# One barrier between stages, semaphores cleared inside the next stage, and two score groups of layer 0's attention issued together

## The chip, the cores and the metric

The kernel runs on all 8 cores of one Trainium2 chip, each with its own share of the work and no exchange between them. A core has five engines: TensorE (PE, and PEld for its weight loads), VectorE (DVE), ScalarE (ACT), GpSimd (POOL) and SyncE (SP, which here issues every DMA). Each engine runs its own instructions in order, and they meet through semaphores. The metric is the device time in microseconds of the slowest core; lower is better.

## What is computed

Two decoder layers on x of shape 4x512x128, each of self-attention, cross-attention and a mixture of experts, each on a layer norm and added to x:

```python
x = x + _L0_attn_ref(_layernorm(x, axis=-1), ...)                 # 16 heads of 64, 2 null keys, alibi, causal
x = x + _L0_xattn_ref(_layernorm(x, axis=-1), ctx_1024, ...)      # 8 heads of 16, 77 keys
x = x + _L0_ffn_ref(_layernorm(x, axis=-1), ...)                  # 160 experts, top 8, and a shared one
x = x + _L1_attn_ref(_layernorm(x, axis=-1), ...)                 # 16 heads of 8, causal
x = x + _L1_xattn_ref(ctx_1024, ctx_1024, _layernorm(x, axis=-1), mask, ...)   # 16 heads of 8
x = x + _L1_ffn_ref(_layernorm(x, axis=-1), ...)                  # 8 experts, top 2
```

Of layer 0's attention this is what the change touches (q and k are normalised per head, the scores carry a bias, and the softmax goes over 512 keys and two null keys):

```python
sim = jnp.einsum('bhid,bhjd->bhij', q, k) * ATTN_SCALE
sim = sim + dist[None, None] * slopes[None, :, None, None]
sim = jnp.where(causal_mask[None, None], neg, sim)
attn = jax.nn.softmax(sim, axis=-1)
out = jnp.einsum('bhij,bhjd->bhid', attn, v)
```

## The kernel before

Two cores share a batch. Both compute layer 0 for all its 512 tokens (four tiles of 128); from layer 1's attention on each core keeps two tiles. The program is six stages one after the other, in the order of the sum above, called here A0, X0, E0, A1, X1 and E1. Each stage is a block with one instruction stream per engine, written by hand in the order in which it is to run; there is no scheduler.

**Between stages** (`end_stage`, lines 104 to 108). A block ends with a barrier: every engine drains, GpSimd gathers the four others' signals and releases them. Then GpSimd alone drains again and clears the semaphores of the stage (L106), and a second barrier (L107) holds all engines until that is done, since the next stage takes the same semaphore numbers again:

```python
self.nc.clear_and_free_semaphores(self.sems)
self.nc.all_engine_barrier()
```

**How a stage starts.** All but A0 start alike. VectorE takes the statistics of the layer norm (L277, L280, L284 or L286), GpSimd raises the variance to the power -1/2 (L299), VectorE writes the normalised tiles z (L289), TensorE transposes them. Meanwhile TensorE runs dummy products on zeros (`keep_busy`, L255), a fixed number in each stage: 12 in X0, 14 in E0 and A1, 8 in X1, 9 in E1, and it takes the transposes after them. GpSimd has work of its own ahead of the power in E0 (a memset, L1454) and in A1 (four memsets, L1739); SP starts the weights' DMAs in E0 and A1. In E0, once the first gate weights have landed and ScalarE has rounded them, GpSimd forms their remainder (L1444).

**A0's main loop** goes over eight pairs g of heads. TensorE's pieces, with short names used below:

- S0, S1, S2: the scores of the next pair, `score(g + 1, n)`, L839, contracting over 64 rows, the two heads side by side. S0 is query tiles 0 and 1, S1 is tile 2 and the two null keys of tile 3, S2 the rest of tile 3. The scores of tiles 0 and 1 lie where tile 3's will, so S2 waits until VectorE has taken those of tiles 0 and 1.
- A, B, C: the transposes of the even head's probabilities, `transpose_probs(2g, n)`, L848, in 4, 3 and 3 blocks of 128x128; A', B', C' those of the odd head.
- Q and K: the transposes of later pairs' queries and keys (L810, four blocks each); V: the values of the pair before (L869).

A to C, Q and K go through a ring of three PSUM banks in the order a, b, q, c, a', b', c', k, and each waits until the piece three places earlier has been copied out. VectorE takes the scores with bias and row maximum (`score`, L716), copies b, c, a', b', c' out of PSUM (`evacuate`, L730) and inverts the row sums (`invert`, L723); ScalarE does the exponentials (L599) and the copies of a, q and k; GpSimd scales the probabilities (L485), tile by tile, after `invert`. A of the next pair waits for tile 3 of that scaling (semaphore `normalized`). In a steady pair TensorE runs S0, A, S1, B, Q, C, S2, A', V, B', C', K. For g = 0 the three score pieces come ahead of A.

Of the kernel before, what the change touches and what calls it, by code (L numbers as in the profile page):

```python
# [45 lines left out]
class Kernel:  # L46


    def __init__(self, nc, ctx, dram, out):
        self.nc, self.ctx, self.dram, self.out = nc, ctx, dram, out  # L50
        self.sems = []
        sb = self.sb
        self.ps = ctx.enter_context(nc.psum_tensor("ps", [P, 8, 512], F32))
        self.x = sb(ctx, "x_resid", [P, NT, D])
        self.xq = sb(ctx, "x_query", [P, NQ, D])
        self.ident = sb(ctx, "ident", [P, P])
        self.ident_bf = sb(ctx, "ident_bf", [P, P], BF16)
        self.mhalf = sb(ctx, "mhalf", [P, H0])
        self.nothing = sb(ctx, "nothing", [P, P], BF16)
        self.table = sb(ctx, "table_probe", [P, 1])  # L60
        self.stats = sb(ctx, "ln_stats", [P, NT, 6])
        self.mv = sb(ctx, "ln_mean_var", [P, NT, 2])
        self.ve = sb(ctx, "ln_var_eps", [P, NT])
        self.rstd = sb(ctx, "ln_rstd", [P, NT])
        self.z = sb(ctx, "ln_out", [P, NT, D])
        self.zq = sb(ctx, "ln_out_query", [P, NQ, D])
        self.var_ready = self.sem("ln_var_ready")
        self.rstd_ready = self.sem("ln_rstd_ready")
        self.ln_step = self.sem("ln_step")
        self.z_ready = self.sem("ln_z_ready")  # L70
        self.passed = self.sem("passed")
        self.stored = self.sem("out_stored")
        self.cleared = self.sem("preload_cleared")
        self.preloaded = self.sem("preloaded")
        self.dense_loaded = self.sem("dense_loaded")
        self.n_ln = 0
        self.sems = []
        self.cross = [CrossWeights(self, "x0_", HC0, False), CrossWeights(self, "x1_", H1, True)]

        self.router = sb(ctx, "f0_router", [P, NE0])  # L80
        self.expert_bias = sb(ctx, "f0_expert_bias", [P, NE0])
        self.shared_gate = sb(ctx, "f0_shared_gate", [P, IN0])
        self.shared_down = sb(ctx, "f0_shared_down", [IN0, P])

        self.qkv1 = sb(ctx, "a1_wqkv", [P, 3 * P])
        self.wo1 = sb(ctx, "a1_wo", [P, P])
        self.bo1 = sb(ctx, "a1_bo", [P, P])
        self.position = sb(ctx, "query_position", [P, NQ])

        self.gate1 = sb(ctx, "f1_gate_w", [P, NE1])  # L90
        self.bias1 = sb(ctx, "f1_bias1", [P, 2, NE1 * FF1 // P])
        self.bias2 = sb(ctx, "f1_bias2", [NE1, P])

        self.select0 = sb(ctx, "f0_select", [P, 5, P], BF16)
        self.select1 = sb(ctx, "f1_select", [3 * NE1, NE1, P], BF16)
# [2 lines left out]
        return ctx.enter_context(self.nc.sbuf_tensor(name, shape, dt))  # L98

    def sem(self, name):  # L100
        self.sems.append(self.nc.alloc_semaphore(name=name))
        return self.sems[-1]

    def end_stage(self):

        self.nc.clear_and_free_semaphores(self.sems)  # L106
        self.nc.all_engine_barrier()  # L107
        self.sems = []

    def bank(self, b):  # L110
# [219 lines left out]
def stage_attention_0(k):  # L330
# [5 lines left out]
    nc, d = k.nc, k.dram  # L336
# [15 lines left out]
    with ExitStack() as ctx:  # L352
# [89 lines left out]

            return ps[half * HD0:(half + 1) * HD0, OB, n * 32:n * 32 + H0 * NULLS].rearrange("p (g e n) -> p e g n", e=2, n=NULLS)[:, half]

        with nc.Block() as block:
            @block.sync
            def _(sp):
                sp.dma_start(k.x[:], d["x"].rearrange("(t p) d -> p t d", p=P)).then_inc(s["x_in"], 16)
# [191 lines left out]
            def _(v):  # L640
# [67 lines left out]
                def score(g, i):  # L708
                    if i == 0:
                        v.wait_ge(s["bias_ready"], g + 1)  # L710
                    v.wait_ge(s["score"], 3 * g + max(i, 1))
                    for e in range(2):
                        if g:

                            v.wait_ge(s["exp_done"], (g - 1) * 2 * NT + 2 * i + e + 1)
                        v.tensor_tensor_reduce(sc[e][i][:], slot(e, i), bias[g % 2][e][:, S - P - i * P:NK], -1.0, 3.0e38, ALU.add, ALU.min,  # L716
                                               nmax[:, g % 2, e, i:i + 1]).then_inc(s["tile_scored"], 1)

                def invert(g, lo, hi):
                    v.wait_ge(s["exp_done"], g * 2 * NT + 2 * hi)  # L720
                    if g >= 2 and lo == 0:
                        v.wait_ge(s["normalized"], 2 * (g - 1))
                    v.reciprocal(rsum[:, g % 2, :, lo:hi], sums[:, g % 2, :, lo:hi]).then_inc(s["rs_ready"], 1)  # L723
# [19 lines left out]
                for g in range(PAIRS):  # L743
                    more = g + 1 < PAIRS
                    if more:
                        score(g + 1, 0)
                        score(g + 1, 1)
                        score(g + 1, 2)
                    evacuate(2 * g, 1)
                    if more:  # L750
                        invert(g + 1, 0, 2)
                    evacuate(2 * g, 2)
                    if more:
                        score(g + 1, 3)
                    evacuate(2 * g + 1, 0)
                    if more:
                        invert(g + 1, 2, 3)
                    if g + 3 < PAIRS:
                        unit_queries(g + 3)
                    evacuate(2 * g + 1, 1)  # L760
                    if more:
                        invert(g + 1, 3, 4)
                    evacuate(2 * g + 1, 2)
# [4 lines left out]
            def _(pe):  # L768
# [124 lines left out]
                for g in range(PAIRS - 1):  # L893
                    score(g + 1, 0)
                    if g == 0:
                        score(1, 1)
                        score(1, 2)
                    transpose_probs(2 * g, 0)
                    if g:
                        score(g + 1, 1)  # L900
                    transpose_probs(2 * g, 1)
                    if g + 2 < PAIRS:
                        prepare_q(g + 2)
                    transpose_probs(2 * g, 2)
                    if g:
                        score(g + 1, 2)
                    transpose_probs(2 * g + 1, 0)
                    if g:
                        values(g - 1)
                    transpose_probs(2 * g + 1, 1)  # L910
                    transpose_probs(2 * g + 1, 2)
                    if g + 3 < PAIRS:
                        prepare_k(g + 3)
# [27 lines left out]
def cross_attention(k, c, x, tiles, scale, causal, at_start=None, on_pool=None, on_vector=None, on_scalar=None):  # L941
# [19 lines left out]
    with ExitStack() as ctx:  # L961
# [46 lines left out]
            return ps[:, TOK, 0:2 * P].rearrange("p (n c) -> p n c", c=32)  # L1008


        with nc.Block() as block:
            @block.gpsimd
            def _(pool):
                if at_start is not None:
# [328 lines left out]
def stage_experts_0(k):  # L1343
# [19 lines left out]
    with ExitStack() as ctx:  # L1363
# [56 lines left out]

        STEPS = PAIRS + LEAD + LAG

        with nc.Block() as block:
            @block.sync
            def _(sp):
                def load(name, raw, blk, split):
# [240 lines left out]
def stage_attention_1(k):  # L1667
# [18 lines left out]
    with ExitStack() as ctx:  # L1686
# [40 lines left out]
            g = h // 4 + 1  # L1727
            return g if h >= 0 and h % 4 == 0 and g < G else None

        with nc.Block() as block:  # L1730
            @block.sync
            def _(sp):
                k.dense.load(k, sp)
# [266 lines left out]
def stage_experts_1(k):  # L2000
# [18 lines left out]
    with ExitStack() as ctx:  # L2019
# [24 lines left out]
            e = w - SPREAD - 1  # L2044
            return e if 0 <= e < NE1 else None

        with nc.Block() as block:  # L2047
            @block.sync
            def _(sp):
                out = k.out.rearrange("(t p) d -> p t d", p=P)  # L2050
# [180 lines left out]
def build(nc, dram, out):  # L2231
    with ExitStack() as ctx:
        k = Kernel(nc, ctx, dram, out)
        for stage in STAGES:
            stage(k)
            k.end_stage()


# ---- launch: lays the arrays out and runs the program once
# [65 lines left out]
```

## Time and profile before

| | |
|---|---|
| time before | 414.28 us, median of 3 runs (413.86 to 416.71) |
| the profiled execution | 419.31 us, of which the span of the slowest core (core 2) is 417.6 us; cores 408.9 to 417.6 us |
| busy share of the span | PE 89%, PEld 60%, DVE 65%, ACT 64%, POOL 53% |
| A0 / X0 / E0 / A1 / X1 / E1 on core 2 | end at 128.7 / 152.4 / 296.2 / 352.6 / 375.7 / 417.5 us |

The span is counted from the first to the last instruction of the program on a core; the profiled execution's own time holds what lies around it. Engines marked with a q (DVEq, POOLq) are their sequencers: drains and semaphore instructions stand there, without being counted as busy. The granted clock is TensorE's: 1.0 is 2.4 GHz, 0.5 is 1.2 GHz. Matmul durations overlap, so the distance between two starts says what a matmul occupies.

### The profile page before, as it was taken

The numbers are of one execution on the slowest core, as the hardware profiler recorded it, in microseconds if no ns is written. First come the engines' busy times: TensorE is split into PE (matmuls) and PEld (weight loads), VectorE is DVE, ScalarE is ACT, GpSimd is POOL, SyncE is SP. The second block draws the span as 40 slices with busy tenths as digits, with TensorE's granted clock in tenths as the row PEclk, the third lists the DMA queues.
The fourth block names the chain that finished last, engine by engine and source line by source line (L and its number), as shares of the span: only waits on it lengthen the run. The fifth ranks groups of instructions, "written<-read, shape, count | busy, mean of one in ns | idle before, by whom it ended". The sixth has DMA issues, their size and how long they took to land. (4 is left out here: it accounts for less than half of the span.)

```text
span 417.6 us, 6754 instructions; the slowest of 8 cores (408.9 to 417.6 us)
## 1 busy us (share of the span) xinstructions
PE 370.1 (89%) x2146; PEld 252.1 (60%) x2146; DVE 271.4 (65%) x707; ACT 265.4 (64%) x568; POOL 220.8 (53%) x270
## 2 busy tenths in 40 slices
PE   7896889999897978999999999999778696978994
PEld 3674655665484535767777777755346474444794
DVE  2886667877425737769866666684488772635674
ACT  2786766777511725898888898863257683673561
POOL 4401876766403861669998888788120000960442
PEclk9886969999999979999999999999978999998598
DMA  7530000000000011533323322110340000000000
GB/s 135 137 82 2 0 2 0 2 2 1 2 1 0 2 52 51 135 94 100 87 66 103 100 68 59 52 52 0 95 207 2 0 2 0 2 3 0 2 0 13
DMA packets 28499, 17.87 MB, mean 43 GB/s; under 512 B 3560, under 2 KB 27568, under 8 KB 28464
## 3 DMA queue, kind: packets, MB, share of 16 engines
q1 hardware_dynamic: 28464, 17.44, 15.1%
q8 instruction: 17, 0.28, 0.3%
q14 instruction: 18, 0.15, 0.1%
HBM read 17.30 MB, written 0.13 MB: 42 GB/s over the span
## 5 line engine op out<-in xcount | busy, mean ns | idle before, releaser
L1589 ACT ACTIVATE f_act_h<-ps 128x512 f32<-128x512 f32 x80 | 47.1, 598 | 12.8 <-PE ps L249 11.2
L1605 DVE TENSOR_TENSOR f_hid<-f_act_h,ps 128x512 f32<-128x512 f32 x80 | 50.6, 676 | 4.0 <-PE ps L1484 4.0
L1452 POOL TENSOR_TENSOR f_hl<-f_hid,f_hh 128x512 fp32r<-128x512 f32 x39 | 50.8, 1307 | 2.6 <-ACT f_hh L1561 2.6
L1609 DVE TENSOR_TENSOR f_hl<-f_hid,f_hh 128x512 fp32r<-128x512 f32 x34 | 32.9, 967 | 26.8 <-ACT f_hh L1561 26.2
L1561 ACT ACTIVATE f_hh<-f_hid 128x512 fp32r<-128x512 f32 x73 | 45.8, 630 | 6.0 <-DVE f_hid L1605 6.0
L485 POOL TENSOR_SCALAR a_prob<-a_prob,a_rsum 128x130 f32<-128x130 f32 (+3 forms) x64 | 35.9, 577 | 22.7 <-DVE a_rsum L723 22.6
L599 ACT ACTIVATE a_prob<-a_sc,a_nmax 128x130 f32<-128x130 f32 (+3 forms) x64 | 35.3, 555 | 9.3 <-DVE a_nmax L716 8.8
L1444 POOL TENSOR_TENSOR f_gl<-f_raw_g,f_gh 128x512 fp32r<-128x512 f32 x20 | 30.2, 1509 | 17.5 <-ACT f_gh L1545 17.5
L716 DVE CUSTOM_DVE_ANT_0 a_sc<-ps,a_bias 128x130 f32<-128x130 f32 (+3 forms) x64 | 28.3, 490 | 13.3 <-PE ps L839 9.8
L255 PE MATMUL ps<-nothing 128*128 128x512 bf16 x94 | 28.7, 465 | 5.7 <-PEq L107 4.4
L299 POOL TENSOR_TENSOR ln_rstd<-ln_var_eps,mhalf 128x4 f32<-128x4 f32 (+1 forms) x6 | 5.5, 918 | 53.2 <-DVE ln_var_eps L286 52.1
L247 PE MATMUL ps<-f_hh,f_dh 128*128 128x512 f32 x73 | 32.7, 448 | 0.0
L247 PE MATMUL ps<-f_xh,f_gh 128*128 128x512 f32 x80 | 32.4, 405 | 0.2 <-POOL f_gl L1444 0.2
L1448 POOL TENSOR_TENSOR f_dl<-f_raw_d,f_dh 128x512 fp32r<-128x512 f32 x20 | 27.9, 1397 | 7.1 <-ACT f_dh L1552 7.1
L248 PE MATMUL ps<-f_xh,f_gl 128*128 128x512 f32 x80 | 31.6, 396 | 0.0
L730 DVE COPY a_pt<-ps 128x384 f32<-128x384 f32 (+1 forms) x40 | 22.7, 573 | 13.6 <-PE ps L848 13.6
L249 PE MATMUL ps<-f_xl,f_gh 128*128 128x512 f32 x80 | 31.5, 394 | 0.0
L249 PE MATMUL ps<-f_hl,f_dh 128*128 128x512 f32 x73 | 28.8, 394 | 0.0
L848 PE MATMUL ps<-ident,a_prob 128*128 128x128 f32 x160 | 26.1, 292 | 2.8 <-POOL a_prob L485 2.3
L248 PE MATMUL ps<-f_hh,f_dl 128*128 128x512 f32 x73 | 28.6, 391 | 0.0
L839 PE MATMUL ps<-a_kT,a_qT 64*128 64x130 f32 (+4 forms) x160 | 27.6, 463 | 0.6 <-DVE a_nmax L716 0.6
L848 PEld LDWEIGHTS ps<-ident,a_prob 128*128 128x128 f32 x160 | 18.1, 146 | 12.6 <-issue 6.9
(336 smaller groups left out, 897.6 us busy)
## 6 DMA issues: line engine op xcount, KB each, us to landing
f_raw_g<-in_expert_gates SPq DMA_DIRECT2D x20, 256.0 KB, 3.3
f_raw_d<-in_expert_downs SPq DMA_DIRECT2D x20, 256.0 KB, 3.0
f_dense<-in_dense_pairs SPq DMA_DIRECT2D x4, 768.0 KB, 8.2
a_qn<-in_L_attn_w_q SPq DMA_DIRECT2D x1, 512.0 KB, 7.1
a_kn<-in_L_attn_w_kv SPq DMA_DIRECT2D x1, 512.0 KB, 8.8
a_vv<-in_L_attn_w_kv SPq DMA_DIRECT2D x1, 512.0 KB, 10.3
a_wo<-in_L_attn_w_out SPq DMA_DIRECT2D x1, 512.0 KB, 6.5
x_resid<-in_x SPq DMA_DIRECT2D x1, 256.0 KB, 2.8
```

The costliest lines, as they stand in the source:

```text
L247: pe.matmul(out, lh, rh, start=start, stop=False, skip_group_check=skip)
L248: pe.matmul(out, ll, rh, start=False, stop=False, skip_group_check=skip)
L249: return pe.matmul(out, lh, rl, start=False, stop=stop, skip_group_check=skip)
L485: last = pool.tensor_scalar(prob[:, g % 2, e, i, 0:keys(i)], prob[:, g % 2, e, i, 0:keys(i)], rsum[:, g % 2, e, i:i + 1], 0.0, ALU.mult, A ...
L599: act.activation(prob[:, g % 2, e, i, 0:keys(i)], sc[e][i][:], ACT.Exp, scale=-1.0, bias=nmax[:, g % 2, e, i:i + 1], accum_out=sums[:, g % ...
L848: last = pe.transpose(ps[:, bank, at:at + P], prob[:, h // 2 % 2, h % 2, i, NULLS + kt * P:NULLS + (kt + 1) * P], k.ident[:])
L1444: pool.tensor_tensor(gl[g % WR][:], raw_g[g % WR][:], gh[g % WR][:].bitcast(F32), ALU.subtract).then_inc(s["gl_out"], 1)
L1452: pool.tensor_tensor(hl[w % R][:], hid[w % R][:], hh[w % R][:].bitcast(F32), ALU.subtract).then_inc(s["hl_odd"], 1)
L1561: act.activation(hh[w % R][:], hid[w % R][:], ACT.Copy).then_inc(s["hh_done"], 1)
L1589: act.activation(act_h[w % RA][:], k.bank(HB[w % len(HB)]), ACT.Silu).then_inc(s["act_done"], 1)
L1605: v.tensor_tensor(hid[w % R][:], act_h[w % RA][:], k.bank(CB[w % len(CB)]), ALU.mult).then_inc(s["hid_done"], 1)
L1609: v.tensor_tensor(hl[w % R][:], hid[w % R][:], hh[w % R][:].bitcast(F32), ALU.subtract).then_inc(s["hl_even"], 1)
```

## The change

Two things are changed. First, between stages the second barrier goes, except after the last stage. Each stage takes semaphore numbers that were free while the stage before it ran (`fresh`), so that GpSimd's drain and clear now stand at the head of its stream in the next stage, while the other engines go on. The barrier that ends a block takes another form: each engine drains and then signals with an instruction of its own, where before the drain itself signalled, and GpSimd no longer drains ahead of the gather. Second, in A0's loop S1 moves behind Q and S2 directly behind S1, ahead of C; on VectorE the copy of b moves ahead of the scoring of tile 2, and the scoring of tile 3 ahead of the copy of c.

```diff
--- before.py
+++ after.py
@@ -48,7 +48,7 @@
 
     def __init__(self, nc, ctx, dram, out):
         self.nc, self.ctx, self.dram, self.out = nc, ctx, dram, out
-        self.sems = []
+        self.sems, self.fresh = [], list(nc.free_semaphores)
         sb = self.sb
         self.ps = ctx.enter_context(nc.psum_tensor("ps", [P, 8, 512], F32))
         self.x = sb(ctx, "x_resid", [P, NT, D])
@@ -98,13 +98,15 @@
         return ctx.enter_context(self.nc.sbuf_tensor(name, shape, dt))
 
     def sem(self, name):
-        self.sems.append(self.nc.alloc_semaphore(name=name))
+        self.sems.append(self.nc.alloc_semaphore(name=name, num=self.fresh.pop(0)))
         return self.sems[-1]
 
-    def end_stage(self):
-
+    def end_stage(self, last):
+
+        self.fresh = list(self.nc.free_semaphores)
         self.nc.clear_and_free_semaphores(self.sems)
-        self.nc.all_engine_barrier()
+        if last:
+            self.nc.all_engine_barrier()
         self.sems = []
 
     def bank(self, b):
@@ -442,7 +444,7 @@
 
             return ps[half * HD0:(half + 1) * HD0, OB, n * 32:n * 32 + H0 * NULLS].rearrange("p (g e n) -> p e g n", e=2, n=NULLS)[:, half]
 
-        with nc.Block() as block:
+        with nc.Block(no_gpsimd_drain=True) as block:
             @block.sync
             def _(sp):
                 sp.dma_start(k.x[:], d["x"].rearrange("(t p) d -> p t d", p=P)).then_inc(s["x_in"], 16)
@@ -745,13 +747,12 @@
                     if more:
                         score(g + 1, 0)
                         score(g + 1, 1)
-                        score(g + 1, 2)
                     evacuate(2 * g, 1)
                     if more:
+                        score(g + 1, 2)
                         invert(g + 1, 0, 2)
+                        score(g + 1, 3)
                     evacuate(2 * g, 2)
-                    if more:
-                        score(g + 1, 3)
                     evacuate(2 * g + 1, 0)
                     if more:
                         invert(g + 1, 2, 3)
@@ -896,14 +897,13 @@
                         score(1, 1)
                         score(1, 2)
                     transpose_probs(2 * g, 0)
-                    if g:
-                        score(g + 1, 1)
                     transpose_probs(2 * g, 1)
                     if g + 2 < PAIRS:
                         prepare_q(g + 2)
+                    if g:
+                        score(g + 1, 1)
+                        score(g + 1, 2)
                     transpose_probs(2 * g, 2)
-                    if g:
-                        score(g + 1, 2)
                     transpose_probs(2 * g + 1, 0)
                     if g:
                         values(g - 1)
...
@@ -2233,7 +2233,7 @@
         k = Kernel(nc, ctx, dram, out)
         for stage in STAGES:
             stage(k)
-            k.end_stage()
+            k.end_stage(stage is STAGES[-1])
 
 
 # ---- launch: lays the arrays out and runs the program once
```

The five other blocks open in the same way as the first. How the change moves instructions, in TensorE's stream in one steady pair of A0. Before (L839 scores, L848 transposes of probabilities, L810 of queries, L869 values):

```order
L839 MATMUL ps<-a_kT,a_qT 128x130 x2
L839 MATMUL ps<-a_kT,a_qT 128x258 x2
L848 MATMUL ps<-ident,a_prob 128x128 x4
L839 MATMUL ps<-a_kT,a_qT 128x386 x2
L839 MATMUL ps<-a_kT,a_qT 128x2 x2
L848 MATMUL ps<-ident,a_prob 128x128 x3
L810 MATMUL ps<-ident,a_qn 128x128 x4
L848 MATMUL ps<-ident,a_prob 128x128 x3
L839 MATMUL ps<-a_kT,a_qT 128x512 x2
L848 MATMUL ps<-ident,a_prob 128x128 x4
L869 MATMUL ps<-a_pt,a_vv 64x512 x2
```

The same pair in the changed kernel, where the scores are L840, the transposes L849 and L811:

```order
L840 MATMUL ps<-a_kT,a_qT 128x130 x2
L840 MATMUL ps<-a_kT,a_qT 128x258 x2
L849 MATMUL ps<-ident,a_prob 128x128 x7
L811 MATMUL ps<-ident,a_qn 128x128 x4
L840 MATMUL ps<-a_kT,a_qT 128x386 x2
L840 MATMUL ps<-a_kT,a_qT 128x2 x2
L840 MATMUL ps<-a_kT,a_qT 128x512 x2
L849 MATMUL ps<-ident,a_prob 128x128 x7
```

A and B now stand together (x7) and so do C and A'; the three score rows 386, 2 and 512 have no transposes between them.

VectorE's stream in such a pair, from the scoring of tile 2 on (`a0_sc02` is tile 2 of the even head, `a0_sc03` tile 3; `ptr_b`, `ptr_c` and `ptr_a` say that B, C and A' have been transposed). Before:

```order
L716 ISA a0_sc02,a0_nmax<-ps,a0_bias00 128x386 [waits a0_exp_done,a0_score]
L716 ISA a0_nmax 128x1
L716 ISA a0_sc12,a0_nmax<-ps,a0_bias01 128x386 [waits a0_exp_done]
L716 ISA a0_nmax 128x1
L730 COPY a0_pt2<-ps 128x384 [waits a0_ptr_b]
L723 RECIPROCAL a0_rsum<-a0_sums 128x2x2 [waits a0_normalized,a0_exp_done]
L730 COPY a0_pt2<-ps 128x384 [waits a0_ptr_c]
L716 ISA a0_sc03,a0_nmax<-ps,a0_bias00 128x514 [waits a0_exp_done,a0_score]
L716 ISA a0_nmax 128x1
L716 ISA a0_sc13,a0_nmax<-ps,a0_bias01 128x514 [waits a0_exp_done]
L716 ISA a0_nmax 128x1
L730 COPY a0_pt3<-ps 128x512 [waits a0_ptr_a]
```

And in the changed kernel:

```order
L732 COPY a0_pt2<-ps 128x384 [waits a0_ptr_b]
L718 ISA a0_sc02,a0_nmax<-ps,a0_bias00 128x386 [waits a0_exp_done,a0_score]
L718 ISA a0_nmax 128x1
L718 ISA a0_sc12,a0_nmax<-ps,a0_bias01 128x386 [waits a0_exp_done]
L718 ISA a0_nmax 128x1
L725 RECIPROCAL a0_rsum<-a0_sums 128x2x2 [waits a0_normalized,a0_exp_done]
L718 ISA a0_sc03,a0_nmax<-ps,a0_bias00 128x514 [waits a0_exp_done,a0_score]
L718 ISA a0_nmax 128x1
L718 ISA a0_sc13,a0_nmax<-ps,a0_bias01 128x514 [waits a0_exp_done]
L718 ISA a0_nmax 128x1
L732 COPY a0_pt2<-ps 128x384 [waits a0_ptr_c]
L732 COPY a0_pt3<-ps 128x512 [waits a0_ptr_a]
```

The copy of b has moved ahead of tile 2, and the copy of c behind both scorings of tile 3.

## Rows read from the trace of the kernel before

**Rows 1.** One source line, L107 (second barrier), whole run: who waited, us, times.
```profile
  DVE ln_stats L277: 5.0, 5
```

**Rows 2.** Source lines of the two barriers X0 to E0: VectorE's release, ns, first to last start.
```profile
L1011 DVEq EVENT_SEMAPHORE  x1: 21/21/21, 152.6 to 152.6; - x1
...
L107 DVEq EVENT_SEMAPHORE  x1: 21/21/21, 153.5 to 153.5; - x1
```

**Rows 3.** The same two releases, X1 to E1.
```profile
L1011 DVEq EVENT_SEMAPHORE  x1: 21/21/21, 375.9 to 375.9; - x1
...
L107 DVEq EVENT_SEMAPHORE  x1: 21/21/21, 376.5 to 376.5; - x1
```

**Rows 4.** Timeline of VectorE at E0's start: start us, us, what, [idle before, releaser].
```profile
153.57 0.87 DVE L277 BATCH_NORM_STATS2 ln_stats<-x_resid 128x6 f32<-128x128 f32 x4 [1.22 <-PEq L107]
...
156.50 1.11 DVE L289 TENSOR_SCALAR ln_out<-x_resid,ln_mean_var,ln_rstd 128x128 f32<-128x128 f32 x4 [1.14 <-POOL ln_rstd L299]
```

**Rows 5.** Source line L106 (drain and clear), all six: ns min/median/max.
```profile
L106 POOLq DRAIN  x6: 95/102/134, 128.9 to 416.9; - x6
L106 POOLq EVENT_SEMAPHORE_RANGE_CLEAR  x6: 159/188/331, 129.1 to 417.0; - x6
```

**Rows 6.** Timeline of TensorE at E0's start, core 2.
```profile
153.57 5.59 PE L255 MATMUL ps<-nothing 128*128 128x512 bf16 x14 [1.54 <-PEq L107]
159.00 0.60 PE L1505 MATMUL ps<-ident,ln_out 128*128 128x128 f32 x4
```

**Rows 7.** The same on core 3, with VectorE's normalised tiles.
```profile
149.50 4.48 PE L255 MATMUL ps<-nothing 128*128 128x512 bf16 x14 [1.54 <-PEq L107]
154.61 0.66 PE L1505 MATMUL ps<-ident,ln_out 128*128 128x128 f32 x4 [0.63 <-DVE ln_out L289]
...
153.21 1.26 POOL L1444 TENSOR_TENSOR f_gl<-f_raw_g,f_gh 128x512 fp32r<-128x512 f32 x1 [0.81 <-ACT f_gh L1545]
...
152.43 2.12 DVE L289 TENSOR_SCALAR ln_out<-x_resid,ln_mean_var,ln_rstd 128x128 f32<-128x128 f32 x4 [1.14 <-POOL ln_rstd L299]
```

**Rows 8.** Core 2, dummies: stretch; us, busy us (instructions) by engine, clock, DMA share, GB/s.
```profile
153.57:159.00 5.43, 5.42 (x15) 1.97 (x15) 4.19 (x15) 1.09 (x3) 4.13 (x3) 0.55 0.50 146
```

**Rows 9.** The same view for core 3's dummies.
```profile
149.50:153.98 4.48, 4.48 (x14) 1.60 (x14) 3.27 (x13) 1.09 (x3) 3.56 (x3) 0.70 0.61 176
```

**Rows 10.** Timeline of GpSimd at A1's start.
```profile
298.69 1.01 POOL L299 TENSOR_TENSOR ln_rstd<-ln_var_eps,mhalf 128x4 f32<-128x4 f32 x1 [0.54 <-DVE ln_var_eps L286]
```

**Rows 11.** Timeline of TensorE in a steady pair of A0 (g = 3).
```profile
76.97 0.66 PE L848 MATMUL ps<-ident,a_prob 128*128 128x128 f32 x4
77.55 1.04 PE L839 MATMUL ps<-a_kT,a_qT 64*128 64x386 f32 x8
78.52 0.55 PE L848 MATMUL ps<-ident,a_prob 128*128 128x128 f32 x3
78.90 0.60 PE L810 MATMUL ps<-ident,a_qn 128*128 128x128 f32 x4
79.34 0.49 PE L848 MATMUL ps<-ident,a_prob 128*128 128x128 f32 x3
79.76 1.13 PE L839 MATMUL ps<-a_kT,a_qT 64*128 64x512 f32 x4
80.82 0.66 PE L848 MATMUL ps<-ident,a_prob 128*128 128x128 f32 x4
```

**Rows 12.** All engines in that pair: the weight load of A.
```profile
76.96 0.42 PEld L848 LDWEIGHTS ps<-ident,a_prob 128*128 128x128 f32 x4 [0.33 <-POOL a_prob L485]
```

**Rows 13.** Timeline of VectorE in that pair.
```profile
80.94 0.69 DVE L716 CUSTOM_DVE_ANT_0 a_sc<-ps,a_bias 128x514 f32<-128x514 f32 x1 [0.26 <-PE ps L839]
...
82.17 0.69 DVE L730 COPY a_pt<-ps 128x512 f32<-128x512 f32 x1
...
84.30 0.56 DVE L730 COPY a_pt<-ps 128x384 f32<-128x384 f32 x1 [0.78 <-PE ps L848]
```

**Rows 14.** Timeline of TensorE in the first pair (g = 0).
```profile
56.10 1.11 PE L848 MATMUL ps<-ident,a_prob 128*128 128x128 f32 x4 [0.79 <-POOL a_prob L485]
```

More of the change, by code:

```diff
@@ L1008, in by_token @@
             return ps[:, TOK, 0:2 * P].rearrange("p (n c) -> p n c", c=32)
-        with nc.Block() as block:
+        with nc.Block(no_gpsimd_drain=True) as block:
             @block.gpsimd
@@ L1421, in stage_experts_0 @@
         STEPS = PAIRS + LEAD + LAG
-        with nc.Block() as block:
+        with nc.Block(no_gpsimd_drain=True) as block:
             @block.sync
@@ L1728, in with_keys @@
             return g if h >= 0 and h % 4 == 0 and g < G else None
-        with nc.Block() as block:
+        with nc.Block(no_gpsimd_drain=True) as block:
             @block.sync
@@ L2045, in spread_at @@
             return e if 0 <= e < NE1 else None
-        with nc.Block() as block:
+        with nc.Block(no_gpsimd_drain=True) as block:
             @block.sync
```

## Prediction

> **What bounds the kernel now.** I read the page first: TensorE is busy 89% of the slowest core's span, more than any other engine, so what shortens the time is what shortens TensorE's stream or its waits. Then I read two places for what ends TensorE's waits.
>
> The first is the boundary between stages. The view of waits by source line puts 5.0 us of VectorE's idle time down to the second barrier, L107, in five waits [rows 1]; every engine stands in these, and nothing of the next stage can start before. How much of an idle time belongs to the second barrier is read from VectorE's releases by the first (L1011) and by L107: 152.6 and 153.5 into E0, 375.9 and 376.5 into E1 [rows 2, 3]. So E0's wait of 1.22 us [rows 4] is 0.9 between the barriers and 0.3 for the first, which stays.
>
> The second is A0's pair. In a steady pair (g = 3) TensorE's pieces follow each other with hardly a gap from A at 76.97 to A' at 80.82, 3.85 us [rows 11]; A's weight load waited 0.33 us for GpSimd's scaling of tile 3 [rows 12]. So the pair is bound by TensorE's stream and, once in it, by the loop B' to VectorE's copy b', `invert`, GpSimd's scaling, next A.
>
> **The barriers.** What goes is the second barrier at five boundaries. With 0.3 us of each of the five waits left to the first barrier, as at E0, 5.0 - 5 x 0.31 = 3.4 us.
>
> What is added: the drain and the signal are two instructions at each of six barriers. No row shows this pair on one engine; the nearest are the 21 ns of a semaphore instruction [rows 2] and GpSimd's drain of 0.1 us [rows 5]. 0.02 to 0.1 each is 0.1 to 0.6 in all; I take 0.07, nearer to the drain because the signal must leave after it: 0.4.
>
> What is moved: GpSimd's drain and clear now stand ahead of its own work in the next stage, 0.10 + 0.19 us by the medians [rows 5], some 0.4 with the gaps between them; nobody waits for the clear itself. Queued behind it on GpSimd is what it does before the power, then the power, on which VectorE's z waits (1.14 us in E0 [rows 4]) and on z TensorE's transposes. In X0, X1 and E1 the power is the first thing that counts, and VectorE's statistics (0.87 us in E0, the first of its steps [rows 4]) cover 0.4. In A1 the memsets come first, but the power still waited 0.54 us for the variance [rows 10], so 0.4 fits. In E0 it does not fit, since the memset precedes the power and z is 0.4 late. The cover is the dummies: on core 2 fourteen end at 159.00 [rows 6] and z at 156.50 + 1.11 = 157.61 [rows 4], so it costs nothing; on core 3 TensorE already waits 0.63 us for z [rows 7], and it costs all 0.4. Which of the eight cores ends last is open: 0 to 0.4, I take 0.2. SP's weight DMAs in E0 and A1 start earlier by the barrier and are not behind the clear.
>
> The z tiles are also where a rule bears on moving GpSimd's work. They took 1.11 us on core 2 and 2.12 on core 3, where L1444 ran from 153.21 for 1.26 us inside them [rows 4, 7]. The Trainium skill, "SBUF — State Buffer", section "SBUF: two separate sides", says that VectorE and GpSimd share one port pair that is locked for a whole instruction, and the loser stands still. That agrees with core 3; by it z moved 0.4 later could meet L1444 on more cores, up to 1.0 us once, by the difference of the two rows. I leave it out of the sum: L1444 waits for weights whose DMAs start 0.9 earlier too, so either order can come.
>
> Boundaries: 3.4 - 0.4 - 0.2 = **2.8 us** (ends 3.4 - 0.6 - 0.4 = 2.4 and 3.4 - 0.1 = 3.3).
>
> **A0's pairs.** The work is the same; what falls is how often TensorE changes between the 128-row transposes and the 64-row scores. The four blocks of Q take 0.44 us from start to start, 0.11 each. By that A's four should take 0.44 and take 0.58, 0.14 more, where scores follow; C's three take 0.42 for 0.33, 0.09 more, where scores follow; B's three take 0.38, 0.05 more, just after scores [rows 11]. So leaving transposes costs 0.09 to 0.14 and coming back 0.05. From A to A' there were two changes out and two back; there will be one of each. Worked out as a sum: A, B and Q are eleven blocks, 1.21, with 0.14 to leave; S1 0.97 less 0.10, as scores and not transposes follow it (estimated between the two prices); S2 1.06; C 0.38, as B was. 1.21 + 0.14 + 0.87 + 1.06 + 0.38 = 3.66, 0.19 less than 3.85. The least is A's 0.14 alone, the most 0.14 + 0.09 + 0.05 + 0.05 = 0.33. I take the middle, 0.24. Six pairs (g = 1 to 6) have the new order: 1.4 us.
>
> This is paid only if VectorE keeps up. The copy of b moves ahead of tile 2 and the scoring of tile 3 ahead of copy c. Tile 3 takes 1.23 us for both heads (80.94 to 82.17) and began 0.26 after TensorE's S2; before copy b' VectorE still waits 0.78 us for TensorE [rows 13]. S2 comes 0.5 earlier now (76.97 + 1.21 + 0.14 + 0.87 = 79.19, not 79.76), and the copy that it overtakes has nobody waiting: its bank is wanted by C', three pieces later. The 0.78 falls by the gain of a pair and by the part of copy c that lay in a wait; half of it, some 0.4, should be left.
>
> For g = 0 the scores stand ahead of A as before, but VectorE gets the new order too: copy c (0.56 us is such a copy [rows 13]) filled time before tile 3 and now stands between tile 3 and copy a'. What waits behind it is a' and the `invert` of tile 2, and next A(2), which already waits 0.79 us for GpSimd [rows 14]. So 0 to 0.56; I take 0.24, as part of it lies in VectorE's waits. A0: 1.4 - 0.24 = **1.2 us** (ends 6 x 0.14 - 0.56 = 0.3 and 6 x 0.33 = 2.0).
>
> **Sum.** 2.8 + 1.2 = 4.0 us. The profiled execution took 419.31 us by its own time: 415.3. The median of the runs shown is 414.28, 1.2% lower; in that proportion 415.3 is **410.3 us**. The ends, 2.7 and 5.3, give 409.0 to 411.6.
>
> **Rivals.**
> - *A0 gives nothing back.* A's wait of 0.33 us for GpSimd [rows 12] shows the loop through VectorE and GpSimd level with TensorE's stream; if it has no slack, the 0.24 becomes wait for `normalized` at the next A. Against it: the loop starts at B', which comes earlier by the same 0.24. Only 2.8 - 0.24 is left: 416.75, that is 411.7.
> - *TensorE's clock rises earlier.* In E0's dummies the granted clock was 0.55 on core 2, which took 5.43 us for fourteen, and 0.70 on core 3, which took 4.48 [rows 8, 9], both after 1.54 us of idle time [rows 6, 7]. With 0.9 less of it, TensorE may stand at 1.2 GHz for less. Against it: equal idle time gave two clocks. If three of the five starts on the slowest core went from the one row to the other, 3 x 0.95 = 2.9 more: 412.4, that is 407.5. The Trainium skill, "TensorE: Matmul & The Clock Gate", section "Part 1: The HAM clock gate", has throttled as the default and activity as what lifts it, which would speak for this.
> - *The other side: VectorE becomes the bound in A0.* Tile 3's 1.23 us now stand ahead of copy c. If they are not covered, and 0.4 of the 0.78 is left, copy b' and the loop behind it are late by 1.23 - 0.4 = 0.83 in each of six pairs, 5.0; with g = 0's 0.56 and without the 1.4, against the barriers' 2.8, that is 2.8 more: 422.1, or 417.0. With nothing of the 0.78 left it is 6 x 1.23 + 0.56 - 2.8 = 5.1 more, 424.4, or 419.4. It decides once VectorE is later at b' than the 0.78 that it waits there. Against it: it takes the same instructions as before, only in another order.
> - *The boundaries don't pay.* If what starts a stage waited for transfers or for z alone, 3.4 would shrink to the 0.9 of one or two starts: 1.2 + 0.9 less the added 0.4, 1.7: 412.6. Against it: VectorE's first statistics wait for the barrier and nothing else.
>
> **How the numbers follow.** About 1% is what a measurement of this kernel can tell from no change, 410.1 to 418.4. Forecast 0.52, its own range 409.0 to 411.6, some 0.21 of it below 410.1; no gain in A0 0.15 (same); the clock 0.18 (faster); boundaries that don't pay 0.05 (same); VectorE the bound 0.10, half of it by its second price (slower), half by its first (same). Faster 0.21 + 0.18 = 0.39, slower 0.05, same 0.56. The range leaves out half of the clock's case and all of VectorE's, 0.19: 407.6 to 412.8.
>
> **What would show it.** Right: at each stage start one release and idle times ahead of L277 of 0.3 to 0.4 us in place of 0.9 to 1.2; GpSimd's clear after the release and the power in A1 without delay; A to A' some 3.6 us in a steady pair; a wait left ahead of copy b'. Wrong: A's wait for GpSimd above 0.5 us in steady pairs; TensorE waiting for z in E0 on the slowest core; a pair distance unchanged with the pieces shorter; or dummies at another granted clock, which would move the time by more than either part.

## The result and the profile after

The changed kernel took 408.83 us beside 414.79 us of the kernel before, a ratio of 0.9841 (95% interval 0.9805 to 0.9877), 1.6% faster. Forecast were 410.3 us, 1.0% faster. The time lies in the stated range, 407.6 to 412.8, and 0.2 us below the likeliest case's own range.

The profile's page of the changed kernel begins so, for its slowest core (core 5):

```profile
span 407.1 us, 6717 instructions; the slowest of 8 cores (402.3 to 407.1 us)
## 1 busy us (share of the span) xinstructions
PE 364.0 (89%) x2146; PEld 247.4 (61%) x2146; DVE 271.3 (67%) x707; ACT 265.5 (65%) x568; POOL 220.7 (54%) x270
```

TensorE's share is what it was. **The boundaries.** The source line of VectorE's first statistics (L279, before L277) says for whom they waited, in us and times:

```profile
its engine sat idle before it (us, times) until:
  DMA x_resid<-in_x: 3.1, 1
  PEq L1011: 0.8, 2
  PEq L447: 0.4, 1
  PEq L1423: 0.4, 1
  PEq L1730: 0.4, 1
```

Apart from the first row, the load at the program's start, five waits of 0.4 stand where [rows 1] had 5.0 us in five. The exact sums, over the five gaps of one core, are 5.02 and 1.90: 3.12 us less on every core.

**E0's start.** Timeline of all engines on core 5 (start, us, what, [idle before, releaser]), beside [rows 4, 6, 7]:

```profile
145.42 0.87 DVE L279 BATCH_NORM_STATS2 ln_stats<-x_resid 128x6 f32<-128x128 f32 x4 [0.39 <-PEq L1011]
145.42 4.87 PE L257 MATMUL ps<-nothing 128*128 128x512 bf16 x14 [0.72 <-PEq L1011]
...
145.74 1.80 POOL L1454 MEMSET f_parts<- 128x2048 bf16 x1 [2.60 <-remote]
...
147.65 1.02 POOL L301 TENSOR_TENSOR ln_rstd<-ln_var_eps,mhalf 128x4 f32<-128x4 f32 x1
...
148.70 2.07 DVE L291 TENSOR_SCALAR ln_out<-x_resid,ln_mean_var,ln_rstd 128x128 f32<-128x128 f32 x4 [1.14 <-POOL ln_rstd L301]
...
149.15 1.28 POOL L1444 TENSOR_TENSOR f_gl<-f_raw_g,f_gh 128x512 fp32r<-128x512 f32 x1 [0.48 <-ACT f_gh L1545]
...
150.82 0.66 PE L1505 MATMUL ps<-ident,ln_out 128*128 128x128 f32 x4 [0.53 <-DVE ln_out L291]
```

The memset starts 0.32 us after the release, behind the drain and the clear; the power starts at 2.23 (1.88 before, read from core 2's timeline), and z is done 5.35 us after the release. On this core L1444 falls into z again and TensorE waits 0.53 for it.

**A0's pair.** TensorE's timeline in a steady pair, core 5, beside [rows 11]:

```profile
79.15 0.98 PE L849 MATMUL ps<-ident,a_prob 128*128 128x128 f32 x7
79.97 0.60 PE L811 MATMUL ps<-ident,a_qn 128*128 128x128 f32 x4
80.50 2.00 PE L840 MATMUL ps<-a_kT,a_qT 64*128 64x386 f32 x12
82.44 0.98 PE L849 MATMUL ps<-ident,a_prob 128*128 128x128 f32 x7
83.35 1.08 PE L870 MATMUL ps<-a_pt,a_vv 128*64 128x512 f32 x4
```

VectorE's timeline ahead of copy b' in the pair before it:

```profile
77.64 0.56 DVE L732 COPY a_pt<-ps 128x384 f32<-128x384 f32 x1 [0.59 <-PE ps L849]
```

A and B take 0.82, Q with the change out 0.53, S1 and S2 1.94, C and A' 0.91 to the values V. V follows V in 8.60 us on all eight cores where it was 8.85. VectorE still waits 0.59 us ahead of b' (0.78 in [rows 13]).

That makes 3.1 us at the boundaries and, with five whole pairs and the start of a sixth, 1.5 in A0, less 0.14 in the first pair: 4.4 in all, where 4.0 were forecast. The late z hardly shows: in the mean of the cores TensorE's wait for it grew from 0.16 to 0.29 us, and E0 took 142.47 us before and 142.48 after. But A0 had become 3.8 us shorter in the mean of the cores, from 121.63 to 117.85. The experiments look for the rest.

### The profile page after: what moved, and what is told of

It reads as the page before. It is cut to its first block and busy times, and to the rows that moved or that the text cites. A ratio compares the mean times of both kernels' runs of the same rounds, so it can differ in the third digit from the quotient of the medians.

```text
span 407.1 us, 6717 instructions; the slowest of 8 cores (402.3 to 407.1 us)
## 1 busy us (share of the span) xinstructions
PE 364.0 (89%) x2146; PEld 247.4 (61%) x2146; DVE 271.3 (67%) x707; ACT 265.5 (65%) x568; POOL 220.7 (54%) x270
## 5 line engine op out<-in xcount | busy, mean ns | idle before, releaser
L1444 POOL TENSOR_TENSOR f_gl<-f_raw_g,f_gh 128x512 fp32r<-128x512 f32 x20 | 30.1, 1504 | 17.3 <-ACT f_gh L1545 17.2
L257 PE MATMUL ps<-nothing 128*128 128x512 bf16 x94 | 30.5, 488 | 3.8 <-PEq L1011 1.4
L849 PE MATMUL ps<-ident,a_prob 128*128 128x128 f32 x160 | 23.0, 281 | 3.8 <-POOL a_prob L487 2.3
L849 PEld LDWEIGHTS ps<-ident,a_prob 128*128 128x128 f32 x160 | 17.2, 141 | 13.2 <-issue 6.3
L840 PE MATMUL ps<-a_kT,a_qT 64*128 64x130 f32 (+4 forms) x160 | 23.2, 413 | 1.3 <-DVE a_nmax L718 1.3
```

The source lines that it names most:

```text
L257: pe.matmul(k.bank(bank), k.nothing[:], k.nothing[:].unsqueeze(1).to_broadcast([P, 4, P]), start=True, stop=True)
L849: last = pe.transpose(ps[:, bank, at:at + P], prob[:, h // 2 % 2, h % 2, i, NULLS + kt * P:NULLS + (kt + 1) * P], k.ident[:])
```

## The experiments

The table has each kernel's time and ratio, and beside them what its trace shows. "Mean" is the mean of all cores' spans in the runs compared, less that of the kernel before beside it: it does not depend on which core is last. A0, X0 and E0 are lengths of these stages in us, from VectorE's first statistics to the end of the stage's last work, mean of eight cores. "Pair" is the distance V to V. "Late" counts the cores on which the way from A of the second pair (g = 1) to its V took more than its full-speed length (4.44 us in the old order on TensorE, 4.20 in the new, 4.66 in e11), and "half" the cores on which X0's twelve dummies took longer than the 2.37 us of full speed from first to last start. The columns from A0 on come from one profiled execution of each kernel. The kernel before took 414.79 us beside the changed kernel, 417.34 beside e1 to e4, 416.33 beside e5 to e8 and 416.76 beside e9 to e12, so that kernels of different groups are better compared by ratio or mean than by time.

| kernel | us | ratio (95%) | mean | A0 | X0 | E0 | pair | late | half |
|---|---|---|---|---|---|---|---|---|---|
| before | 414.79 | 1 | 0 | 121.63 | 23.28 | 142.47 | 8.85 | 5 | 5 |
| changed | 408.83 | 0.9841 (0.9805 to 0.9877) | | 117.85 | 22.91 | 142.48 | 8.60 | 2 | 3 |
| e1 barriers alone | 412.02 | 0.9875 (0.9840 to 0.9910) | -4.5 | 121.48 | 22.67 | 142.64 | 8.85 | 6 | 0 |
| e2 order alone | 413.09 | 0.9909 (0.9880 to 0.9937) | -2.5 | 118.25 | 24.14 | 142.29 | 8.60 | 2 | 7 |
| e3 changed, again | 409.25 | 0.9820 (0.9789 to 0.9851) | -6.4 | 118.35 | 22.75 | 142.57 | 8.60 | 3 | 1 |
| e4 third barrier | 416.65 | 1.0014 (0.9988 to 1.0040) | +1.7 | 119.85 | 23.26 | 142.82 | 8.85 | 4 | 5 |
| e5 second after A0 | 411.63 | 0.9902 (0.9864 to 0.9940) | -4.6 | 117.81 | 24.03 | 142.51 | 8.60 | 2 | 6 |
| e6 second elsewhere | 411.53 | 0.9906 (0.9873 to 0.9939) | -3.1 | 118.54 | 23.06 | 141.95 | 8.60 | 3 | 4 |
| e7 memset late | 406.91 | 0.9785 (0.9745 to 0.9825) | -7.7 | 118.27 | 22.93 | 142.02 | 8.60 | 4 | 3 |
| e8 dummies at A0's end | 408.49 | 0.9829 (0.9794 to 0.9864) | -6.3 | 118.30 | 22.58 | 142.46 | 8.60 | 3 | 0 |
| e9 first pair old | 409.19 | 0.9822 (0.9788 to 0.9856) | -6.7 | 118.01 | 22.71 | 142.17 | 8.60 | 5 | 1 |
| e10 e7 and e8 | 408.09 | 0.9784 (0.9751 to 0.9817) | -7.8 | 118.23 | 22.63 | 142.14 | 8.60 | 3 | 0 |
| e11 TensorE's order | 415.63 | 0.9990 (0.9956 to 1.0024) | -0.3 | 120.26 | 23.27 | 142.53 | 9.07 | 5 | 2 |
| e12 VectorE's order | 414.79 | 0.9955 (0.9927 to 0.9984) | -1.4 | 119.31 | 22.93 | 142.25 | 8.85 | 2 | 3 |

**The parts (e1 to e4).** e1 is the change without its two hunks in A0 (at 745 on VectorE and at 896 on TensorE), e2 those two alone, e3 the whole again. e4 is the kernel before with one line more:

```diff
         self.nc.all_engine_barrier()
+        self.nc.all_engine_barrier()
```

> The barriers' part alone; A0 in the order of before. Theory 1 (the boundaries give what stands in the trace between the two releases, 3.1 us in five, less up to 0.4 us of late z in E0): 2.7 to 3.1 us faster, 0.993; A0's pair stays 8.85 us. Theory 2 (the shorter idle times raise TensorE's granted clock at the stage starts, and this carries the part of the gain that exceeded the forecast): 5 us faster or more, 0.988, with a higher granted clock in the dummies. Theory 3 (the excess lies in A0's order): at most 3 us faster.

> A0's order alone, on TensorE and VectorE; both barriers as before. Theory 1: a pair of 8.60 us in place of 8.85, five or six times, less 0.14 us in the first pair: 1.1 to 1.4 us faster, 0.997. Theory 2: the same. Theory 3 (the order gives more than the pair shows, about 3 us, as the length of A0 fell from 120.9 to 117.6 us in the median of the cores): 3 us faster, 0.993.

> The changed kernel once more, beside its two parts. Theory 1: 4.2 us faster, the sum of the parts, 0.990; what it was faster beyond that, 6.6 us in all, was the draw of TensorE's clock on the slowest core. Theories 2 and 3: 6 us or more faster again, 0.984, and one part carries the excess.

> The kernel before with a third barrier directly behind the second one after each stage: six more idle times of one barrier each, no clear. Theory 1: each costs what a barrier costs from release to release, 0.3 to 0.4 us, 1.5 to 2.4 us slower in all, 1.005. Theory 2: idle time costs more than itself, by a lower clock in the next stage's start: 4 us slower or more, 1.010.

Each part gave more than its rows: the barriers 4.5 us in the mean of the cores where the trace has 3.1, the order 2.5 where it has 1.1 to 1.4. Theory 1 falls for both. The table says where the excess lies. With the barriers alone X0's dummies run at full speed on all eight cores. On its core 0, TensorE's timeline:

```profile
124.18 0.42 PE L1167 MATMUL ps<-x_ctxT,x_wt 128*128 128x77 f32 x2 [1.11 <-PEq L447]
124.43 0.39 PE L1168 MATMUL ps<-x_wt,x_ctxT 128*77 128x128 f32 x2
124.65 2.75 PE L257 MATMUL ps<-nothing 128*128 128x512 bf16 x12
```

With the order alone A0 is 3.4 us shorter than before and X0 longer. The third barrier added 1.7 us in the mean of the cores; VectorE's waits there, as its source line in e4 has them, grew from 5.0 to 6.8 us:

```profile
  PEq L108: 6.8, 5
```

The idle time that e4 added cost its own length by the mean, and by the slowest core no measurable time; why the two differ was not tried. In its profiled execution A0 was 1.8 us shorter than before, with the same code: a draw, that is, a clock that differs from core to core and run to run. So by the mean more idle time did not cost more clock, while less of it gained some.

**Where the boundary's excess lies (e5, e6, e8).** e5 keeps the second barrier after A0 alone, e6 after the four next stages, e8 puts work on TensorE while VectorE adds A0's result:

```diff
-            k.end_stage(stage is STAGES[-1])
+            k.end_stage(stage is STAGES[-1] or stage is STAGES[0])    # e5
+            k.end_stage(stage is not STAGES[0])                       # e6
...
                 project(PAIRS - 1).then_inc(s["y_tok"], 1)
+                keep_busy(k, pe, 1, 4)                                # e8
```

> The changed kernel with the second barrier kept at one boundary alone, A0 to X0. Theory 1 (a barrier costs its own time and nothing else): 0.7 us slower than the changed kernel's 409.25, 410.0. Theory 2 (this boundary's idle time lowers TensorE's granted clock in X0's dummies, on most cores, and TensorE is late there): 0.7 us and 0.8 to 1.6 more, 410.8 to 411.6, X0's dummies at half speed on 5 or more of 8 cores.

> The changed kernel with the second barrier kept at the four other boundaries (X0 to E0, E0 to A1, A1 to X1, X1 to E1), not at A0 to X0. Theory 1: 5.0 - 1.1 - 4 x 0.38 = 2.4 us slower than the changed kernel's 409.25, 411.7. Theory 2: the same 2.4 us, as the clock is paid at A0 to X0; X0's dummies at full speed on most cores. If idle time costs clock at every boundary: 4 us or more, 413.

> The changed kernel with four dummy products on TensorE behind the last of A0, while VectorE adds the result to x. Theory 2 (what TensorE does ahead of X0 sets the clock of X0's start): X0's dummies at full speed on all cores, and A0 not longer, 0.3 to 0.5 us faster than the changed kernel in the mean of the cores (3 of 8 cores had half speed there). Theory 1 (the clock there is a draw): X0's dummies as before, no change or 0.1 us slower.

One barrier after A0 took back 2.4 us of e3's 409.25 (1.9 by the mean) where its own length is 0.8 (VectorE's gap there went from 0.38 to 1.16). TensorE's timeline of e5, core 1, and of e8, core 2:

```profile
122.25 0.68 PE L1165 MATMUL ps<-x_ctxT,x_wt 128*128 128x77 f32 x2 [1.89 <-PEq L109]
122.72 0.63 PE L1166 MATMUL ps<-x_wt,x_ctxT 128*77 128x128 f32 x2
123.15 5.32 PE L257 MATMUL ps<-nothing 128*128 128x512 bf16 x12
128.27 0.37 PE L1240 MATMUL ps<-ident,ln_out 128*128 128x128 f32 x1
```

```profile
121.47 1.03 PE L257 MATMUL ps<-nothing 128*128 128x512 bf16 x4
122.92 0.42 PE L1166 MATMUL ps<-x_ctxT,x_wt 128*128 128x77 f32 x2 [0.42 <-PEq L447]
...
123.40 2.75 PE L257 MATMUL ps<-nothing 128*128 128x512 bf16 x12
```

After 1.89 us of idle time twelve dummies took 5.32 us, after 0.42 us 2.75: TensorE at 1.2 and at 2.4 GHz (granted clock 0.50 and 1.00 over them). Without the four dummies, after 1.11 us, both occur: of all traces here, X0's dummies were at full speed on 20 of 48 cores with the second barrier after A0, on 36 of 48 without it, on 16 of 16 with dummies at A0's end, and X0 took 23.5, 22.8 and 22.6 us in the mean. Theory 2 holds at this boundary, as a matter of how often: e11 and e12, which keep the barrier, have only 2 and 3 cores at half speed. The Trainium skill, "TensorE: Matmul & The Clock Gate", section "Part 1: The HAM clock gate", says that the throttled state is the default and activity lifts it; e5 with six cores at half speed and e8 with none agree.

e6 came out at theory 1's time, 411.53 for 411.7. By the mean, its four barriers cost 3.3 us, where VectorE's four gaps grew by 2.7 (from 1.53 to 4.25), and X0 was at half speed on four cores although nothing was changed ahead of it: here a draw remains.

e8's X0 is 0.2 us shorter than e3's, and no time is won: E1, further on, took 35.56 us in the mean of its cores, 34.21 in e3.

The traces show where E1's length comes from, and that the clock was also paid at A1 to X1. With the second barrier there, X1's eight dummies were at full speed on none of 48 cores, e6's among them; without it on 25 of 64, and X1 took 22.8 and 22.1 us in the mean. TensorE's timeline of e6, core 0, and of e8, core 2:

```profile
347.01 3.62 PE L257 MATMUL ps<-nothing 128*128 128x512 bf16 x8
```

```profile
346.03 1.89 PE L257 MATMUL ps<-nothing 128*128 128x512 bf16 x8
```

But 21 of these 25 cores then took 37.0 us in E1, none of the 39 others without that barrier did, and 8 of the 48 with it; nearly all others took 32 to 34. In E1 on e8's core 2 the granted clock fell again, to 0.53 from 10 to 20 us after its start:

```profile
376.80:386.80 10.00, 10.00 (x42) 7.89 (x42) 6.76 (x17) 5.62 (x16) 4.35 (x6) 0.53 0.01 2
```

In the mean X1 and E1 together took 56.8 us with that barrier and 56.6 without: what X1 won by the clock, E1 lost. Five of e8's six cores at full speed in X1 were such cores. Why E1's clock falls after a fast X1 was not tried.

**The excess in A0 (e9, e11, e12).** In the first pair, the new order on VectorE alone changes what TensorE does. Its timeline before, on core 2, and after, on core 5:

```profile
51.73 0.88 PE L848 MATMUL ps<-ident,a_prob 128*128 128x128 f32 x6 [0.45 <-ACT a_qT L586]
53.82 0.63 PE L810 MATMUL ps<-ident,a_kn 128*128 128x128 f32 x4 [1.21 <-DVE a_pt L730]
...
63.71 2.38 PE L869 MATMUL ps<-a_pt,a_vv 128*64 128x512 f32 x16
```

```profile
48.84 0.55 PE L849 MATMUL ps<-ident,a_prob 128*128 128x128 f32 x3 [0.46 <-ACT a_qT L588]
50.38 0.55 PE L849 MATMUL ps<-ident,a_prob 128*128 128x128 f32 x3 [0.99 <-DVE a_pt L732]
51.07 0.63 PE L811 MATMUL ps<-ident,a_kn 128*128 128x128 f32 x4
...
57.53 2.38 PE L870 MATMUL ps<-a_pt,a_vv 128*64 128x512 f32 x16
```

Before, B' and C' run together and TensorE then waits 1.21 us in one piece; after, it waits 0.99 for the later copy c, and C' follows. From K to V it is 9.89 us on the one core and 6.46 on the other. Work by stretch (us, busy time by engine, granted clock, DMA share, GB/s), before and after:

```profile
53.82:63.71 9.89, 9.10 (x42) 5.74 (x42) 5.34 (x20) 5.42 (x17) 7.04 (x12) 0.65 0.01 2
```

```profile
51.07:57.53 6.46, 5.67 (x42) 3.75 (x42) 5.03 (x21) 5.14 (x17) 5.81 (x10) 1.00 0.01 3
```

e9 is the changed kernel with VectorE's old order for g = 0 only; e11 and e12 are the kernel before with one engine's half of the new order (the hunk at 896 alone, the hunk at 745 alone). e9's edit:

```diff
                     if more:
                         score(g + 1, 0)
                         score(g + 1, 1)
+                    if g == 0:
+                        score(g + 1, 2)
                     evacuate(2 * g, 1)
-                    if more:
+                    if more and g:
                         score(g + 1, 2)
+                    if more:
                         invert(g + 1, 0, 2)
+                    if g == 0:
+                        evacuate(2 * g, 2)
+                    if more:
                         score(g + 1, 3)
-                    evacuate(2 * g, 2)
+                    if g:
+                        evacuate(2 * g, 2)
```

> The changed kernel with VectorE's old order in the first pair (g = 0) alone: copy c ahead of the scoring of tile 3 there. Theory 1 (the first pair lost 0.14 us by the order, the six others won 0.25 each, and the rest of A0's gain is a draw): 0.14 us faster, A0 118.1 us in the mean of the cores. Theory 2 (in the first pair TensorE's one wait of 1.22 us ahead of K, which the new order cuts into pieces by C', is what lets the granted clock fall at 51 to 61 us): A0 2 us longer in the mean of the cores, 120 to 121, with half speed there on 4 or more cores, and 1 to 2 us slower in all.

> The kernel before with the new order on TensorE alone. VectorE's copy of b then stands behind the scoring of tile 2, which waits for an S1 that comes 0.7 us later, so A' waits for its bank. Theory A (the switches of TensorE carry the pair's gain, VectorE's order only keeps up): 8.60 us in a pair, as in the changed kernel. Theory B (both orders are needed): 8.7 us or more, with a wait of TensorE ahead of A'.

> The kernel before with the new order on VectorE alone. Theory A: no switch less on TensorE, so a pair of 8.85 us. Theory B: the scoring of tile 2 stands behind a copy of b that comes 0.4 us later, and the loop through the exponentials and GpSimd gets longer: 8.9 us or more. In the first pair the new order holds, so by theory 2 above A0's clock at 51 to 61 us is that of the changed kernel, at full speed on most cores, and A0 is 119.5 us or less in the mean of the cores.

e12 has no gain in a pair (8.85), and yet A0 is 119.31 us and the kernel 0.45% faster. Only two of its cores are late. TensorE's timeline and its clock there, core 0:

```profile
52.23 0.55 PE L847 MATMUL ps<-ident,a_prob 128*128 128x128 f32 x3 [0.99 <-DVE a_pt L730]
52.91 0.63 PE L809 MATMUL ps<-ident,a_kn 128*128 128x128 f32 x4
```

```profile
52.91:59.63 6.72, 5.93 (x43) 3.83 (x43) 4.79 (x19) 5.31 (x17) 5.89 (x10) 1.00 0.01 2
```

e9 put the one wait back and five cores were late; on core 3:

```profile
50.03 0.63 PE L818 MATMUL ps<-ident,a_kn 128*128 128x128 f32 x4 [1.21 <-DVE a_pt L732]
...
52.30 1.66 PE L856 MATMUL ps<-ident,a_prob 128*128 128x128 f32 x7 [0.79 <-POOL a_prob L487]
```

```profile
50.03:58.12 8.09, 7.30 (x42) 5.03 (x42) 5.03 (x21) 5.29 (x17) 5.80 (x10) 0.79 0.01 2
```

So the place is shown, as a matter of how often: over all traces the clock fell here on 25 of 40 cores with VectorE's old order in the first pair and on 24 of 72 with the new, and the way from A to V was longer than at full speed by 1.0 and 0.2 us in the mean. The size that theory 2 gave e9 is not: that way grew by 0.5 us in the mean of the cores (4.95 for 4.44 in e3), not by 2. A0 came out at 118.01 us, the 118.1 of theory 1, as the stretch ahead of the first transposes, with the same code, was 0.7 us shorter than in e3, and the time stayed 409.19. So e9 alone does not tell the first pair's clock from a draw.

e11 shows what VectorE's half is for. TensorE's timeline in a steady pair, core 4:

```profile
74.36 2.00 PE L839 MATMUL ps<-a_kT,a_qT 64*128 64x386 f32 x12
76.30 0.55 PE L848 MATMUL ps<-ident,a_prob 128*128 128x128 f32 x3
77.11 0.63 PE L848 MATMUL ps<-ident,a_prob 128*128 128x128 f32 x4 [0.27 <-DVE a_pt L730]
```

A' waits for its bank, the copy of b, which stands behind a scoring that waits for the later S1. A pair takes 9.07 us, 0.22 more than before. The two halves are worth nothing or less in a pair, and 0.25 together.

**E0's late z (e7, e10).**

```diff
-                pool.memset(parts[:].rearrange("p t q c -> p (t q c)"), 0.0).then_inc(s["parts_zero"], 1)
                 layernorm_pool(k, pool)
                 gate_low(0)
+                pool.memset(parts[:].rearrange("p t q c -> p (t q c)"), 0.0).then_inc(s["parts_zero"], 1)
```

> The changed kernel with GpSimd's memset of E0 behind the power and behind the first remainder L1444 instead of ahead of the power. z is done at 2.6 to 2.8 us after the release in place of 4.4 to 5.4. Theory 1 (z is late in E0 where the dummies run at full speed, TensorE waiting 0.6 to 1.0 us for it): 0.3 to 0.9 us faster than the changed kernel's 409.25, where the slowest core has its dummies at full speed. Rival (the dummies end E0's start on the slowest core): no change, 409.2.

> The changed kernel with E0's memset late and the four dummy products at A0's end. Both effects add: X0 22.5 us on all cores (0.35 less in the mean of the cores), E0 141.9 (0.5 less): 0.3 us faster than the late memset alone (406.9), 406.6. Rival: the time that X0 wins is lost again in E1, whose length went from 34.2 to 35.6 in the mean of the cores with the dummies: 407 to 408.

Timeline of e7, its slowest core (core 3), whose release was at 147.83:

```profile
149.40 1.02 POOL L301 TENSOR_TENSOR ln_rstd<-ln_var_eps,mhalf 128x4 f32<-128x4 f32 x1 [3.41 <-DVE ln_var_eps L288]
150.46 1.12 DVE L291 TENSOR_SCALAR ln_out<-x_resid,ln_mean_var,ln_rstd 128x128 f32<-128x128 f32 x4 [1.14 <-POOL ln_rstd L301]
...
152.12 1.27 POOL L1444 TENSOR_TENSOR f_gl<-f_raw_g,f_gh 128x512 fp32r<-128x512 f32 x1 [1.70 <-ACT f_gh L1545]
153.06 0.60 PE L1505 MATMUL ps<-ident,ln_out 128*128 128x128 f32 x4
```

The power now waits only for the variance, z is done 3.75 us after the release (later than the 2.6 to 2.8 that I expected), clear of L1444, and TensorE waits for no z on any core. E0 is 0.55 us shorter than in e3. The kernel took 406.91 us, 0.9785 of before and the lowest time here; that it is 2.3 us faster than e3 (1.3 by the mean) and not 0.9 is more than E0 shows, and the rest was not placed. Together with e8's dummies it was not faster (408.09, the same by ratio and mean): X0 was 0.3 us shorter and X1 0.7 longer than in e7, while E1, where the rival looked, took 34.53 for 34.32.

## Why the prediction was right or wrong

- **Boundaries: right.** Forecast 3.4 less 0.07 for each separate signal; measured 3.12 in five. VectorE's remaining gap is 0.38 at A0's end where 0.31 was left after taking out the second barrier.
- **E0: less than taken.** I took 0.2 of 0 to 0.4. The power was 0.35 late as worked out, but TensorE's wait for z grew by 0.13 in the mean of the cores, and E0's length did not grow. e7's and e10's E0 are some 0.4 shorter than the changed kernel's 142.48, with the power 0.66 earlier. L1444 fell into z on four of eight cores, as before, but on seven of eight in e1 and in e3. The rule of the Trainium skill, "SBUF — State Buffer", section "SBUF: two separate sides", that I left out of the sum agrees: VectorE's z took 2.07 us where GpSimd's operation began inside it, and 1.12 in e7 where it did not.
- **The pair: right.** 0.24 forecast, 0.25 measured. **The first pair:** 0.24 of loss taken, 0.14 measured (A of g = 0 to A of g = 1: 7.17 before, 7.31 after, at full speed on both).
- **VectorE's slack:** 0.4 forecast ahead of b', 0.59 measured; so that rival fell. TensorE does wait for VectorE in e11, where TensorE's order stands without VectorE's.
- **TensorE's clock: the step that failed.** I set it aside as a rival at 0.18 and priced it at three of five stage starts. Net it paid at one, A0 to X0, as what X1 won was lost in E1, and at a place that I had not looked at, A0's first pair. There I charged the edit 0.24 for time on VectorE and did not ask what it does to TensorE's wait. The way from A to V in g = 1 was 5.7, 6.2 and 5.1 us in before, e1 and e4, and 4.4 in the changed kernel, e2 and e3: 1.25 less, of which 0.24 is the pair's. So A0's term, 1.2 forecast, is 1.3 by the pairs and the first pair, and 1.0 more by the clock (0.8 over all traces, 0.5 in e9 alone); X0's start gave 0.65 (23.5 less 22.8).

The sum by these, with nothing for E0: 3.1 + 1.3 + 1.0 + 0.65 = 6.05 us, against 6.0 measured (414.79 less 408.83), 6.4 by e3's mean and 7.5 by its ratio. Forecast were 4.0. That the sum comes so near is in part luck, as its terms are means of cores and the time is that of the slowest. A further 0.5 of A0's shorter length (before, e1 and e4 against the changed kernel, e2 and e3; 1.4 between the two kernels' own traces) lies ahead of the first transposes, where the kernels are the same, and is a draw. The time lies in the stated range because half of the clock's case had been taken into it.

## What to carry to other kernels

A barrier costs at least what stands between its releases, and that can be read exactly. But idle times of TensorE, here 1.1 to 1.9 us ahead of X0's dummies and 1.21 in A0's first pair, went with the clock of the work behind them, so each edit, on whatever engine, is to be asked what it does to TensorE's longest wait. Dummies put into the wait at A0's end kept the clock in X0 on 16 of 16 cores and won no time in all. Two streams that feed each other are reordered together: either half alone was worth nothing in the pair.

## What was not expected of the hardware

The granted clock went with one wait's place and length: one wait of 1.21 us ahead of K, or 0.99 us ahead of C' and none ahead of K, with the same work, went with late cores in 25 of 40 and 24 of 72. And the gain from a shorter wait was not a loss from a longer one: by the mean, a third barrier cost its length and no more. What X1 won by the clock was lost in E1 (37.0 us on 21 of the 25 cores with X1 at full speed), so that such gains do not add up.
